# Another order of calls in four engines' loops of a six-layer attention stack, with the back of a unit one loop step later

**Trace summary.** The page is one execution under the profiler, slowest core; times in us unless marked ns, Lnnn a source line. Parts: engine busy times, 40 slices in busy tenths (PEclk is TensorE's granted clock), DMA queues, the critical chain, the costliest instruction groups (busy, mean ns, idle before and its releaser), DMA issues.

```text
span 530.2 us, 9989 instructions; the slowest of 8 cores (523.8 to 530.2 us)
## 1 busy us (share of the span) xinstructions
PE 370.2 (70%) x3632; PEld 288.8 (54%) x3632; DVE 315.0 (59%) x790; ACT 259.6 (49%) x720; POOL 191.7 (36%) x195
## 2 busy tenths in 40 slices
PE   0300485454796566578888989898888889898864
PEld 0100461242696245456766767676767677676743
DVE  1889885535112372646767665767576676757622
ACT  1132311032442221237668684959586776858473
POOL 0814311022279220305253452515252624435130
PEclk9999999995799675879999999999999999999967
DMA  4998000000000000000002200500050023000000
GB/s 111 279 343 325 1 1 1 0 1 2 1 1 0 0 1 0 1 2 2 1 1 97 110 1 1 206 1 3 1 205 1 2 66 140 2 1 1 3 1 10
DMA packets 4020, 25.53 MB, mean 48 GB/s; under 512 B 923, under 2 KB 2180, under 8 KB 2820
## 3 DMA queue, kind: packets, MB, share of 16 engines
q1 hardware_dynamic: 3972, 24.89, 13.9%
HBM read 24.76 MB, written 0.13 MB: 47 GB/s over the span
## 4 chain that ended last, share of the span: by engine, by line
PE 43%; issue 14%; DVE 10%; POOL 8%; ACT 6%; POOLq 0%; DVEq 0%; ACTq 0%
PE pA L918 4%; PE pD L1016 4%; DVE arena L1339 4%; PE pD L1009 4%; ACT arena L1125 4%; PE pC L964 4%; POOL arena L645 3%; PE pC L788 3%; POOL arena L640 3%; PE pC L973 2%; PE pC L982 2%; PE pD L895 2%; PE pD L902 2%; DVE mx L1402 2%; PE pA L779 1%
## 5 line engine op out<-in xcount | busy, mean ns | idle before, releaser
L645 POOL TENSOR_TENSOR arena<-arena,rsum 128x512 f32<-128x512 f32 x48 | 49.4, 1039 | 103.2 <-DVE rsum L1418 102.9
L640 POOL TENSOR_TENSOR arena<-arena 128x512 f32<-128x512 f32 x48 | 60.9, 1270 | 27.3 <-DVE arena L1339 27.3
L957 PE MATMUL pC<-xsT,WL 128*128 128x128 f32 x384 | 53.2, 288 | 17.0 <-DVE arena L1339 12.3
L1339 DVE TENSOR_TENSOR arena<-pC,tables 128x1024 f32<-128x1024 f32 x48 | 56.7, 1220 | 11.2 <-ACT arena L1118 11.2
L957 PEld LDWEIGHTS pC<-xsT,WL 128*128 128x128 f32 x384 | 47.2, 197 | 23.8 <-issue 20.1
L1125 ACT ACTIVATE arena<-pA,nm,rq 128x128 f32<-128x128 f32 x96 | 43.0, 473 | 2.4 <-DVE nm L1406 2.4
L1125 ACT ACTIVATE arena<-pB,nm,rq 128x128 f32<-128x128 f32 x96 | 43.3, 495 | 0.0
L850 PE MATMUL pC<-arena 128*16 128x8 f32 x256 | 7.0, 174 | 43.1 <-DVE arena L1444 43.1
L1402 DVE TENSOR_REDUCE mx<-pA 128x4 f32<-128x512 f32 x24 | 16.5, 688 | 28.0 <-PE pB L918 28.0
L168 POOL TENSOR_TENSOR N<-N,minus_half 128x1 f32<-128x1 f32 x14 | 7.7, 550 | 66.8 <-DVE N L161 57.3
L850 PEld LDWEIGHTS pC<-arena 128*16 128x16 f32 x256 | 6.9, 103 | 44.0 <-DVE arena L1444 44.0
(11 more groups left out here) (299 smaller groups left out, 980.5 us busy)
## 6 DMA issues: line engine op xcount, KB each, us to landing
WL<-w_l SPq DMA_DIRECT2D x6, 2624.0 KB, 10.5
arena<-mw SPq DMA_DIRECT2D x2, 2048.0 KB, 21.3
W<-w SPq DMA_DIRECT2D x1, 1540.0 KB
R<-r SPq DMA_DIRECT2D x1, 840.0 KB, 7.5
rope_sb<-rope SPq DMA_DIRECT2D x1, 384.0 KB
B<-l_b SPq DMA_DIRECT2D x1, 384.0 KB
W<-w SPq DMA_DIRECT2D x1, 268.0 KB, 5.9
key_heads_sb<-key_heads SPq DMA_DIRECT2D x1, 256.0 KB
```

The lines of the kernel that those rows point to most:

```text
L640: pool.tensor_tensor(r[:, 4 * x + 1 + half, :], r[:, 4 * x + 1 + half, :], r[:, 4 * x + 3 * (1 - half), :], ALU.add).then_inc(done[f"{name ...
L645: pool.tensor_tensor(prob[:, 4 * g:4 * g + 4, :], prob[:, 4 * g:4 * g + 4, :], rsum[:, in_group(g)].unsqueeze(2).to_broadcast([T, 4, T]), ...
L957: ins = pe.matmul(bank[name][:, 128 * c:128 * c + 128], weight(n, W_QKV + x * INNER + 512 * half + 128 * c, 128), xsT[:], start=True, stop ...
L1339: dve.tensor_tensor(out_, src, tab, ALU.mult).then_inc(done[f"{name}m{b}"], 1)
```

**Old kernel.**

| | before |
|---|---|
| runs, us | 530.1, 531.15, 542.84 (median 531.15) |
| profiled execution, us | 531.98 |
| span of the profiled core, us | 530.2 |
| busy in the span: PE, PE weight loads, DVE, ACT, POOL | 70%, 54%, 59%, 49%, 36% |
| chain that ended last: PE, issue, DVE, POOL, ACT | 43%, 14%, 10%, 8%, 6% |
| one unit of the stack, from one `attended` to the next (371.75 to 396.24 us) | 24.49 us |
| busy in it: PE, DVE, ACT, POOL | 21.61, 16.70, 17.40, 10.04 us |
| granted PE clock in it | 1.00 |

**Task.**

```python
        def attn_layer(x, Wqkv, qs, ksc, Wo):
            b, n, _ = x.shape
            q, k, v = jnp.split(x @ Wqkv, 3, -1)
            ...
            q = l2norm(q) * qs
            k = l2norm(k) * ksc
            ...
            q = q * cos * scale + rotate_half(q) * sin * scale
            k = k * cos * inv + rotate_half(k) * sin * inv
            out = local_attention(q, k, v)
            out = out.transpose(0, 2, 1, 3).reshape(b, n, INNER)
            return out @ Wo

        def ffn_layer(x, g, bln, W1, b1, W2, b2):
            mu = x.mean(-1, keepdims=True)
            var = ((x - mu) ** 2).mean(-1, keepdims=True)
            xn = (x - mu) / jnp.sqrt(var + 1e-05) * g + bln
            hg = xn @ W1 + b1
            a, gate = jnp.split(hg, 2, -1)
            return a * jax.nn.gelu(gate, approximate=False) @ W2 + b2
        for i in range(DEPTH):
            x = attn_layer(shift_tokens(x), Wqkv[i], q_scale[i], k_scale[i], Wo[i]) + x
            x = ffn_layer(shift_tokens(x), ln_g[i], ln_b[i], W1[i], b1[i], W2[i], b2[i]) + x
        return x
    ...
    x = x + tanh(g_xattn[0]) * L0_xattn(layernorm(x), ctx, ...)
    x = x + tanh(g_ffn[0]) * L0_ffn(layernorm(x), ...)
    x = x + tanh(g_xattn[1]) * L1_xattn(layernorm(x), ctx, ...)
    x = x + tanh(g_ffn[1]) * L1_ffn(layernorm(x), ...)
```

**Modification.** No operation, operand or wait is changed; the calls in the loop bodies of POOL, PE, ACT and DVE stand in another order. Calls for `mid` become calls for `old`, and so on, which moves the place where the step is cut. Beside that, the order within the cycle differs. PE: `down` ahead of all row matmuls, half B of rows ahead of A, one group of transposes (3) between the two halves of key rows, `squares_summed` between the transposes of groups 1 and 2, and `values(.., 0)` behind `projected(.., 1)`. ACT takes the exponentials in the order 0, 3, 1, 2 (before: 1, 2, 0, 3). DVE takes three maxima ahead of the first multiplication and inverts the sums of group 0 behind the fourth. POOL takes `probs` in the order 0, 3, 1, 2, and `attended_kept` ahead of `turned(.., 1, 1)`.

```diff
--- before.py
+++ after.py
@@ -659,24 +659,24 @@
 
             for h in range(UNITS + 3):
                 new, mid, old, late = h, h - 1, h - 2, h - 3
+                if 0 <= old < UNITS:
+                    probs(old, 0)
+                    probs(old, 3)
                 if 0 <= mid < UNITS:
-                    probs(mid, 1)
-                if new < UNITS:
-                    turned(new, 0, 1)
+                    turned(mid, 0, 0)
+                if 0 <= old < UNITS:
+                    probs(old, 1)
+                    probs(old, 2)
                 if 0 <= mid < UNITS:
-                    probs(mid, 2)
-                    probs(mid, 0)
-                if new < UNITS:
-                    turned(new, 0, 0)
+                    turned(mid, 0, 1)
+                if 0 <= old < UNITS:
+                    attended_kept(old)
                 if 0 <= mid < UNITS:
-                    probs(mid, 3)
-                if new < UNITS:
-                    turned(new, 1, 1)
+                    turned(mid, 1, 1)
+                if 0 <= old < UNITS:
+                    root_of_variance(old)
                 if 0 <= mid < UNITS:
-                    attended_kept(mid)
-                    root_of_variance(mid)
-                if new < UNITS:
-                    turned(new, 1, 0)
+                    turned(mid, 1, 0)
 
         @block.tensor
         def _(pe):
@@ -1041,6 +1041,18 @@
             for h in range(UNITS + 3):
                 new, mid, old, late = h, h - 1, h - 2, h - 3
                 if 0 <= late < UNITS:
+                    probs_turned(late, 1)
+                if 0 <= old < UNITS:
+                    squares_summed(old)
+                if 0 <= late < UNITS:
+                    probs_turned(late, 2)
+                    outputs(late, 0)
+                    outputs(late, 1)
+                    projected(late, 0)
+                    projected(late, 1)
+                if 0 <= old < UNITS:
+                    values(old, 0)
+                if 0 <= late < UNITS:
                     shifted(late)
                 if 0 <= old < UNITS:
                     values(old, 1)
@@ -1048,36 +1060,27 @@
                     query_norms_turned(old)
                 if 0 <= late < UNITS:
                     normed_turned(late)
+                if mid >= 0 and mid < B:
+                    next_turned(mid)
+                if 0 <= late < UNITS:
                     next_residual(late)
                     gate_up(late)
                     linear_up(late)
                 if 0 <= old < UNITS:
                     scores(old)
-                if mid >= 0 and mid < B:
-                    next_turned(mid)
                 if 0 <= late < UNITS:
                     down_turned(late)
-                if 0 <= mid < UNITS:
-                    rows_of(mid, 0, 0)
-                    rows_of(mid, 0, 1)
-                if 0 <= late < UNITS:
                     down(late)
                 if 0 <= mid < UNITS:
+                    rows_of(mid, 0, 1)
+                    rows_of(mid, 0, 0)
+                    rows_of(mid, 1, 1)
+                if 0 <= old < UNITS:
+                    probs_turned(old, 3)
+                if 0 <= mid < UNITS:
                     rows_of(mid, 1, 0)
-                    rows_of(mid, 1, 1)
-                if 0 <= old < UNITS:
-                    probs_turned(old, 1)
-                    probs_turned(old, 2)
+                if 0 <= old < UNITS:
                     probs_turned(old, 0)
-                if 0 <= mid < UNITS:
-                    values(mid, 0)
-                    squares_summed(mid)
-                if 0 <= old < UNITS:
-                    probs_turned(old, 3)
-                    outputs(old, 0)
-                    outputs(old, 1)
-                    projected(old, 0)
-                    projected(old, 1)
 
         @block.scalar
         def _(act):
@@ -1294,36 +1297,36 @@
 
             for h in range(UNITS + 3):
                 new, mid, old, late = h, h - 1, h - 2, h - 3
+                if 0 <= old < UNITS:
+                    squared(old, 0, 1)
+                    squared(old, 0, 0)
+                if 0 <= late < UNITS:
+                    exps(late, 3)
+                    exps(late, 1)
+                if 0 <= old < UNITS:
+                    squared(old, 1, 1)
+                if 0 <= late < UNITS:
+                    exps(late, 2)
+                if 0 <= old < UNITS:
+                    squared(old, 1, 0)
+                if 0 <= late < UNITS:
+                    probs_turned_out(late, 0)
+                    probs_turned_out(late, 1)
+                    probs_turned_out(late, 3)
+                    probs_turned_out(late, 2)
+                    attended_out(late, 0)
+                    attended_out(late, 1)
+                    gelu_table(late)
+                if 0 <= old < UNITS:
+                    values_out(old, 0)
+                    values_out(old, 1)
+                if 0 <= late < UNITS:
+                    gelus(late)
+                    exp_table(late)
                 if 0 <= mid < UNITS:
                     x_out_turned(mid)
                 if 0 <= old < UNITS:
-                    exps(old, 1)
-                if 0 <= mid < UNITS:
-                    squared(mid, 0, 0)
-                    squared(mid, 0, 1)
-                if 0 <= old < UNITS:
-                    exps(old, 2)
                     exps(old, 0)
-                if 0 <= mid < UNITS:
-                    squared(mid, 1, 0)
-                    squared(mid, 1, 1)
-                if 0 <= old < UNITS:
-                    exps(old, 3)
-                    probs_turned_out(old, 0)
-                    probs_turned_out(old, 1)
-                if 0 <= mid < UNITS:
-                    values_out(mid, 0)
-                if 0 <= old < UNITS:
-                    probs_turned_out(old, 2)
-                    probs_turned_out(old, 3)
-                    attended_out(old, 0)
-                    attended_out(old, 1)
-                    gelu_table(old)
-                if 0 <= mid < UNITS:
-                    values_out(mid, 1)
-                if 0 <= old < UNITS:
-                    gelus(old)
-                    exp_table(old)
 
         @block.vector
         def _(dve):
@@ -1773,39 +1776,41 @@
 
             for h in range(UNITS + 3):
                 new, mid, old, late = h, h - 1, h - 2, h - 3
-                if 0 <= old < UNITS:
-                    attended(old)
-                    moments_out(old)
-                    normed(old)
+                if 0 <= late < UNITS:
+                    attended(late)
+                    moments_out(late)
+                    normed(late)
+                if 0 <= old < UNITS:
+                    query_norms_out(old)
+                if 0 <= late < UNITS:
+                    normed_out(late)
+                if 0 <= old < UNITS:
+                    keys_normed(old)
+                if 0 <= late < UNITS:
+                    gated(late)
+                if 0 <= old < UNITS:
+                    maxima(old, 0)
+                    maxima(old, 1)
+                    maxima(old, 3)
                 if 0 <= mid < UNITS:
-                    query_norms_out(mid)
-                if 0 <= old < UNITS:
-                    normed_out(old)
+                    multiplied(mid, 0, 1)
+                if 0 <= old < UNITS:
+                    maxima(old, 2)
+                    sums_inverted(old, 0)
+                    sums_inverted(old, 3)
+                if 0 <= late < UNITS:
+                    x_out(late)
                 if 0 <= mid < UNITS:
-                    keys_normed(mid)
-                if 0 <= old < UNITS:
-                    gated(old)
+                    multiplied(mid, 0, 0)
+                if 0 <= old < UNITS:
+                    sums_inverted(old, 1)
                 if 0 <= mid < UNITS:
-                    maxima(mid, 1)
-                    maxima(mid, 2)
-                    maxima(mid, 0)
-                    sums_inverted(mid, 1)
-                if new < UNITS:
-                    multiplied(new, 0, 0)
-                    multiplied(new, 0, 1)
+                    multiplied(mid, 1, 1)
+                if 0 <= old < UNITS:
+                    sums_inverted(old, 2)
                 if 0 <= mid < UNITS:
-                    sums_inverted(mid, 2)
-                    maxima(mid, 3)
-                    sums_inverted(mid, 0)
-                if 0 <= old < UNITS:
-                    x_out(old)
-                if new < UNITS:
-                    multiplied(new, 1, 0)
-                    multiplied(new, 1, 1)
-                if 0 <= mid < UNITS:
-                    sums_inverted(mid, 3)
-                if new < UNITS:
-                    norms_inverted(new)
+                    multiplied(mid, 1, 0)
+                    norms_inverted(mid)
 
             dve.wait_ge(done["x"], UNITS)
             for g in range(NG):
```

(24 more changed lines are left out.)

**Forecast.** PE's work was taken to bound each unit; +0.35 and +0.5 us gave some 0.85 a unit, up to +10 us over 11 or 12 units, of which +7 was kept: 538 us, 8 times in 10 between 525 and 547.

**Effect.** New time over old: 1.0119, so slower.

The changed kernel takes 536.9 us (median of 4 runs, 535.75 to 538.14) against 530.62 us before. The ratio is 1.0119, with a 95% interval of 1.0083 to 1.0155: slower by a little over 1%. It is taken over the fast runs alone, so that one run of each kernel, 542.84 us before and 538.14 us after, is left out of it.

The account below looks back on a forecast made before the run.

Parts of the forecast that it names:

- PE's work bounds the unit, and only its waits can change: Unit of the stack: 24.49 us with PE busy 21.61, so PE sets the pace; only some 2.9 us of waits move.
- What the change gives back: 0.4 us at the shift behind `attended`, 0.4 us ahead of the query rows: Per unit, `values(.., 0)` behind the projection fills 0.4 us at the shift; `down` ahead of the rows fills another 0.4.
- Transposes of group 3 between the key rows: a new wait of 2.2 us: Transpose of group 3 starts near +8.0 after the scores, PE free since about +5.8: a new wait of 2.2 us.
- +0.35 us before `attended`: From the scores' end, `attended` ends near +16.9 us instead of +16.55, with 8.5 us of work behind the new wait.
- +0.5 us behind `attended`: `values(.., 0)`, 0.9 us of matmuls, holds the shift, and with it the norm and the MLP, back by 0.5 us.
- The sum, 0.85 us a unit: +0.35 before and +0.5 behind `attended`, some 0.85 us a unit; over 11 or 12 units up to +10 us.
- The way to the other side, 522 us, if the wait shrank: ACT and DVE end group 3 a microsecond sooner: PE's waits fall 0.7 us a unit, time 522 us; no own chance.

**Why the prediction was right on the time and wrong on the mechanism.**

The predicted time, 538 us, was close to the 536.9 measured, and slower was the right side. But the terms that it is added up from don't stand as put.

**PE's work bounds the unit, and only its waits can change.** The work is the same, but the time that it takes isn't fixed: it can run at another clock. The prediction took the granted clock of 1.00 inside the stack as given. This is the step that failed, and the main cause lies in it. The changed order makes two waits of PE of 1.4 and 1.8 us, 1.1 us of work apart; before, the largest was 0.9 us. In the second, or up to 0.6 us behind its end, the granted clock fell to 0.50, for some 3 us or more, in 28 of 80 units, which took 25.5 to 27.0 us instead of 24.54. With four unused matmuls placed in the second wait, and the order left as changed, no unit was long and the kernel took 531.21 us, 1.001 of before (0.9994 to 1.0026). The same matmuls in the first wait left 535.25 us and 24 long units. At full clock the busy time moved as well, from 21.61 to 21.03 us a unit, while the waits grew from 2.8 to 3.4: a sum of waits alone would have given 0.6 us a unit too much. The Trainium skill, page "TensorE: Matmul & The Clock Gate", section "HAM oscillation — how this bites in real kernels", tells of a kernel in which PE's waits for DMA of about 3 to 5 us between groups of matmuls drop the clock to half, so that the next group starts slow each time. The trace agrees with the drop, 0.50 at the wait, and differs in the rest: no wait in these units was longer than 1.8 us, and only about a third of the units met a fall.

**What the change gives back: 0.4 us at the shift behind `attended`, 0.4 us ahead of the query rows.** Right: both waits are gone from the changed kernel.

**Transposes of group 3 between the key rows: a new wait of 2.2 us.** Right in kind: it came, at 1.8 us, released by the product on POOL. The transposes started 7.7 us after the scores instead of the 8.0 forecast. Its cause was right in part: with the sums of group 0 inverted behind the third maximum already, ahead of a multiplication and the fourth maximum, the wait fell by 0.5 us, to 1.3 us.

**+0.35 us before `attended`.** Wrong in sign. Its own terms, 8.0 us to the transposes, 8.5 of work and 0.3 of `attended` itself, give 16.8 and not 16.9. From the first maximum to `attended` the kernel before took 16.25 us (379.99 to 396.24) and the changed one 16.09 (380.94 to 397.03). The wait came sooner and was shorter, and the work behind it was 0.2 us shorter than counted. The new wait, and the one for DVE ahead of the first key half, which grew from 0.9 to 1.4 us and which the prediction leaves out, were paid for by waits that went, one of 0.8 us ahead of a transpose and one of 0.4 ahead of the query rows, and by the 1.0 us of `values(.., 0)` that moved away.

**+0.5 us behind `attended`.** Mis-sized. The shift starts 0.66 us behind the start of `attended` instead of 0.35, and the stretch up to the next scores' end grew from 8.24 to 8.45 us: +0.2.

**The sum, 0.85 us a unit.** At full clock it was +0.05 (24.49 to 24.54), because 0.16 us less before `attended` and 0.2 more behind it nearly cancel. The order itself costs nothing measurable as long as the clock stays up, as the kernel with the filled second wait shows: its units take 24.52 to 24.55 us. The time came out near the forecast because the slow-clock units made ten units 8.8 us longer on the profiled core (with the +0.05 of each, 9.3), though six of the other cores lost only about 3.5 (4.0 in all). The clock at the end of the stack, 0.92 instead of 0.79 and 0.70, gave back 3.2 on all cores but one. Over the eight cores of the profiled executions the mean span grew only from 527.2 to 529.4 us. That the forecast met the time is chance; it had neither of these terms.

**The way to the other side, 522 us, if the wait shrank.** Its condition, a microsecond, wasn't met: the wait was 0.4 us shorter than forecast. With the sums inverted earlier it shrank by 0.5 more, and a unit at full clock gained only 0.08, as a later wait for POOL grew from 0.2 to 0.6 us. PE's waits in all rose by 0.6 us a unit and did not fall by 0.7.

**What to carry to other kernels.**

When an order of calls is judged by the sum of an engine's waits, look also at how long the single waits are and where they stand. With four unused matmuls added, PE waited for 2.5 us a unit in all in two kernels; with waits of 1.4, 0.9 and 0.2 us the clock stayed at 1.00, with 0.5, 1.8 and 0.2 us it fell to 0.50 in 24 of 80 units. Compare units one by one in the trace before explaining a mean. Two kinds of unit, 24.54 and 25.7 us, under one order of calls say that something beside the count of waits differs between them; here it was the granted clock. Where a wait can't be removed, unused matmuls in it show whether it is the clock that costs.

**What the runs showed of the hardware that was not expected.**

- The clock did not follow the longest wait alone. Waits of 1.4, 0.9 and 0.2 us in a unit left it at 1.00; 0.5 and 1.8 us, 1.4 and 1.3 us, and 1.4 and 1.6 us all let it fall in 24 to 32 of the 80 units. What combination decides, and why some units of a core are met and others with the same waits aren't, was not settled.
- The falls are spread over units in a pattern: on six of the eight cores of the changed kernel, units 3, 6 and 10 of the ten are the long ones (25.7 us), on one core there are four, on one six, two of them 26.6 and 27.0 us. In the profiled execution the kernel's time is that of the core that met the most, so it lies above what most cores pay.
- In the drain, which is the last unit and what follows it, seven cores of the changed kernel ran at 0.92 to 0.93 of the clock against 0.79 and 0.70 before, and filling the second wait brought the low clock back (0.79 and 0.67 on core 3). It isn't the order of calls alone that decides this: the eighth core of the changed kernel had 0.79 and 0.70, and with the first wait filled four cores had the high clock and four the low. Why was not tested.
